# The place of three steps in an attention unit: the transposes of P, their copy, and a weight sum

## The diff under test

In TensorE's program the transposes of unit `u - 1` stand directly behind the scores of unit `u`, ahead of the first item instead of behind it. In VectorE's program the copy of the transposed unit `u - 1` moves from behind the scaling of unit `u` to ahead of the wait for the exponential of `u`, and the absolute sums move from that place to the end of the unit, behind the eviction of the first item.

```diff
@@ vector_program
             if u:
                 unit_evict(unit_items(u - 1)[1])
-            for n in ABS_AT[u]:
-                if ON_DVE[n]:
-                    abs_sum(n)
+            if u:
+                copy_t(u - 1)
             e.wait_ge(a_exp, u + 1)
             e.reciprocal(out=lsum[:, 4 + u % 4:5 + u % 4],
                          in_=lsum[:, u % 4:u % 4 + 1]).then_inc(v_rec)
             e.wait_ge(v_rec, u + 1)
             e.tensor_scalar_mul(out=part(pex, u % 2, 2048), in0=part(pex, u % 2, 2048),
                                 scalar1=lsum[:, 4 + u % 4:5 + u % 4]).then_inc(v_norm)
-            if u:
-                copy_t(u - 1)
             unit_evict(unit_items(u)[0])
+            for n in ABS_AT[u]:
+                if ON_DVE[n]:
+                    abs_sum(n)
@@ tensor_program
         for u in range(NU):
             scores(u)
-            item(unit_items(u)[0])
             if u:
                 transpose_p(u - 1)
+            item(unit_items(u)[0])
             item(unit_items(u)[1])
```

## The program it belongs to

```python
mod = (silu(c) @ wmod).reshape(B, 6, 1, -1)      # sa, ca, ga, sb, cb, gb
h = layernorm(x) * (1 + ca) + sa
q, k, v = h @ wq.T, h @ wk.T, h @ wv.T           # 16 heads of 128; rotary on q, k
att = softmax(q @ k.T / sqrt(128)) 
x = x + ga * ((att @ v) @ wo.T)
h = layernorm(x) * (1 + cb) + sb
def weight_quant(w):
    scale = 1.0 / clip(mean(abs(w)), 1e-5)
    return clip(round(w * scale), -1, 1) / scale
x = x + gb * bitlinear(silu(bitlinear(h, w1)) * bitlinear(h, w2), w3)
```

## Where the time went without the edit

| What | Before |
|---|---|
| Time, median of 3 (us) | 2925.0 (2920.7 to 2995.24) |
| The profiled execution's own time (us) | 2922.48 |
| Its span on the slowest core (us) | 2920.9 |
| TensorE matmul busy, share of the span | 2502.3 us, 86% |
| VectorE busy | 1889.1 us, 65% |
| ScalarE busy | 1448.4 us, 50% |
| GpSimd busy | 808.7 us, 28% |
| First and last scores matmul of attention start at (us) | 262.7 and 1285.3 |

### Profiler output for the unedited kernel

The page is one execution under the profiler, slowest core; times in us unless marked ns, Lnnn a source line. Parts: engine busy times, 40 slices in busy tenths (PEclk is TensorE's granted clock), DMA queues, the critical chain, the costliest instruction groups (busy, mean ns, idle before and its releaser), DMA issues.

```text
span 2920.9 us, 41019 instructions; the slowest of 8 cores (2894.6 to 2920.9 us)
## 1 busy us (share of the span) xinstructions
PE 2502.3 (86%) x14000; PEld 1239.4 (42%) x14000; DVE 1889.1 (65%) x2268; ACT 1448.4 (50%) x1773; POOL 808.7 (28%) x685
## 2 busy tenths in 40 slices
PE   0278898889989987669699999999999967799998
PEld 0234444445545544334344444444444432244443
DVE  4554667767767766658867777777777766654343
ACT  0123555555555554423566666666666645543432
POOL 1024555555656545600012222222222200000000
PEclk9989999999999999979899999999999978899999
DMA  9954777887787788653367767767777642264663
GB/s 181 210 143 104 189 193 214 218 209 211 201 213 198 204 231 218 132 145 126 116 227 227 229 226 235 228 229 217 221 234 235 223 153 73 87 191 143 214 202 115
DMA packets 155949, 552.25 MB, mean 189 GB/s; under 512 B 17360, under 2 KB 25168, under 8 KB 150112
## 3 DMA queue, kind: packets, MB, share of 16 engines
q1 hardware_dynamic: 136160, 465.73, 48.4%
q0 software_dynamic: 19584, 83.89, 17.5%
HBM read 612.71 MB, written 20.74 MB: 217 GB/s over the span
## 4 chain that ended last, share of the span: by engine, by line
DVE 27%; issue 20%; PE 19%; DMA 18%; ACT 11%; POOL 1%; another core or an unknown queue 1%; SPq 1%; DVEq 1%; ACTq 0%; POOLq 0%
DMA absr<-w 8%; ACT wld L1094 7%; DVE tern L822 6%; DMA wld<-w 6%; DVE nm L693 6%; PE PA L1348 5%; PE PC L1170 3%; DVE ptr L683 3%; PE PC L1177 3%; PE PC L1348 2%; PE PB L1348 2%; DVE qt L897 2%; DVE ubuf L866 2%; DVE hff L831 2%; DMA mring<-wmc 2%
## 5 line engine op out<-in xcount | busy, mean ns | idle before, releaser
L822 DVE TENSOR_SCALAR tern<-wld 128x1024 bf16<-128x1024 f32 x384 | 374.3, 995 | 481.1 <-ACT wld L1094 363.9
L1094 ACT ACTIVATE wld<-wld,cst,rws 128x1024 f32<-128x1024 f32 x384 | 462.0, 1233 | 214.4 <-DMA wld<-w 213.1
L1038 ACT ACTIVATE pex<-PA,nm 128x2048 bf16<-128x2048 f32 x128 | 252.1, 1969 | 443.3 <-DVE nm L696 425.7
L1310 PE MATMUL PA<-q,tern 128*128 128x512 bf16 x2048 | 449.8, 381 | 4.9 <-DVE du L797 4.9
L513 POOL TENSOR_TENSOR sqacc<-sqacc,ubuf 128x1024 f32<-128x1024 f32 x64 | 195.9, 3061 | 706.0 <-ACT ubuf L1103 706.0
L1177 PE MATMUL PC<-h_sb,wrg 128*128 128x512 bf16 x1536 | 354.4, 385 | 17.3 <-DMA wrg<-wk 9.6
L1348 PE MATMUL PA<-tern,hff 128*128 128x512 bf16 x1024 | 265.6, 419 | 62.2 <-ACT hff L1124 60.2
L693 DVE TENSOR_REDUCE nm<-PA 128x1 f32<-128x2048 f32 x128 | 291.8, 2280 | 34.9 <-PE PA L1227 34.9
L1310 PEld LDWEIGHTS PA<-q,tern 128*128 128x128 bf16 x2048 | 200.8, 98 | 248.7 <-issue 8.6
L1170 PE MATMUL PC<-wvb,h_sb 128*128 128x512 bf16 x1024 | 243.0, 394 | 18.0 <-DMA wvb<-wv 18.0
L1177 PEld LDWEIGHTS PC<-h_sb,wrg 128*128 128x128 bf16 x1536 | 151.5, 99 | 202.9 <-issue 30.4
(11 more groups left out here) (192 smaller groups left out, 3274.4 us busy)
## 6 DMA issues: line engine op xcount, KB each, us to landing
wld<-w SPq DMA_DIRECT2D x512, 512.0 KB, 5.1
absr<-w SPq DMA_DIRECT2D x256, 512.0 KB, 7.0
wrg<-wmr POOLq DMA_DIRECT2D x64, 512.0 KB, 11.0
mring<-wmc POOLq DMA_DIRECT2D x8, 2048.0 KB, 47.0
xrg<-x SPq DMA_DIRECT2D x16, 1024.0 KB, 12.1
wrg<-wk POOLq DMA_DIRECT2D x16, 512.0 KB, 10.3
wrg<-wq POOLq DMA_DIRECT2D x16, 512.0 KB, 12.7
wvb<-wv POOLq DMA_DIRECT2D x16, 512.0 KB, 7.6
```

Of the source, the lines that this page charges most:

```text
L822: e.tensor_scalar(out=part(tn, hf, 1024), in0=part(wld, ring_of(tau, hf) % 4, 1024), scalar1=MAGIC, scalar2=-1.0, op0=ALU.subtract, op1=AL ...
L1038: e.activation(out=part(pex, u % 2, 2048), in_=PA[:, :], func=AF.Exp, bias=nm[:, 4 + u % 4:5 + u % 4], scale=SCALE_S, accum_out=lsum[:, u ...
L1094: e.activation(out=part(wld, n % 4, 1024), in_=part(wld, n % 4, 1024), func=AF.Identity, scale=rws[:, col:col + 1], bias=cst[:, 2:3]).then ...
L1310: i = e.matmul(part(us[f % 2], th, 512), part(tn, kc, 128), q12[:, kc * OWN + th * 512:kc * OWN + (th + 1) * 512], start=(kc == 0), stop=( ...
```

## A guess before measuring

Attention was taken as bound by the exponential-to-exponential loop through VectorE and by TensorE's stream; gains of 17, 9 and 30 us less 18 us lost, about 38 us together, gave 2887 us, range 2855 to 2922.

## On the chip

The kernel now needs 0.95% less time.

| What | Before | After |
|---|---|---|
| Median time (us) | 2925.0 | 2894.17 (2892.84 to 2905.64, 5 runs) |
| Ratio to before, 95% interval | 1 | 0.9905 (0.9877 to 0.9934) |
| The profiled execution's own time (us) | 2922.48 | 2893.29 |
| Span on the slowest core (us) | 2920.9 | 2891.7 |
| Mean span of the 8 cores (us) | 2907.9 | 2881.2 |

By the ratio the change makes the kernel 0.95% faster, 27.8 us of 2925.0 (19 to 36 by the interval). In some executions one or both dies ran at a lower granted clock and took longer; those are left out of the ratio and of all comparisons here, though the median of 2925.0 us before counts one.

A forecast was written before the change was run, and what follows sets the result against it.

The forecast's parts named there:

- Two loops, TensorE near its limit where projections run: Attention: exponential-to-exponential loop through VectorE, 7.59 us in the last head; TensorE's stream about 92% busy, at most some 8% recoverable.
- About 30 us back and 18 us lost in the 96 units heavy with projections, net 12 us: PE-heavy attention units: perhaps 30 us of waits return; TensorE waiting for the scaling behind the scores costs 18 us.
- 9 us in the 18 units behind them: The 18 attention units before the last 14, with few projections: the shorter exponential loop gives 9 us.
- 17 us in the last 14 units, 1.3 us each: Attention units from 114 on, without sums: the exponential loop gets 1.3 us shorter each, 17 us together.
- The way to the other side, a sum straight before the maximum that pushes the time up: Attention: late weight chunks hold the sum, and TensorE pays about 0.6 us over 128 units, 77 less 26 us: 2976 us.
- The sums' waits for loads should shrink: VectorE's absolute sums in attention: load waits of 103.9 us should shrink, each sum starting over 3 us later.

## Looking back

### Why the prediction was right in direction and too large in size

The forecast was 38 us off 2925.0, to 2887 us. Measured were 27.8 us, at a median of 2894.17 us, inside the stated range of 2855 to 2922.

The main cause of the 27.8 us is the copy's new place. Before, VectorE copied the transposed P between scaling one unit and taking the maximum of the next, in the loop that runs from one exponential to the next; now it copies while ScalarE computes the exponential. With the copy alone put back behind the scaling, the other two moves kept, the kernel took 2931.5 and 2935.9 us, beside 2922.5 us of the kernel before on the same chip: no gain is left. The transposes right behind the scores (the turn), alone, gave a ratio to before of 1.0023 (0.9992 to 1.0054) and the sums' move alone 1.0043 (1.0023 to 1.0062), so neither makes the gain. With the early copy and only one of the two beside it, over half of the gain stays: 0.9925 without the turn, 0.9946 without the sums' move, against 0.9905 with all three. Not run was the copy's move without either of the others, so how much it gives by itself is not shown.

- **Two loops, TensorE near its limit where projections run: right.** The prediction said that little can come back there. TensorE's wait for the exponential before the scores, in heads 0 to 11, fell from 41.1 to 2.3 us (mean of 8 cores), and the stretch got only 10.5 of 767.2 us shorter: TensorE's own work and its other waits set the time now (95.7 busy us of 100 from 900 us on, on the slowest core). The loop from one exponential to the next was put at 7.59 us in the last head; that pair is an exception, and most are 6.99 us apart.
- **About 30 us back and 18 us lost in the 96 units heavy with projections, net 12 us: net right, 10.5, by luck, since both parts were put too small.** The loss named, the transposes waiting for the scaling, was 14.4 us in these units and 17.0 us over all. Two losses were not named: the projections of V wait 19.9 us for their weights instead of 10.3, and projections wait 14.3 us for ScalarE to free a bank instead of 1.2, since ScalarE now waits for loads (with VectorE's sums put back beside the exponential, ScalarE's own sums waited 6.3 us for loads in these units instead of 56.6, and this wait was gone). More came back than thought, 54 us (38.8 at the scores, 9.6 at the product with the values, 5.9 at the transposes). Less the three losses, 14.4, 9.6 and 13.1 us, that leaves about 17 us. TensorE's idle time in the stretch as a whole fell by 12.7 us (69.4 to 56.7, mean of 8 cores) and its recorded busy time rose by 2.3, which makes the 10.5; the other 4 us are new waits too short or rare to be told apart.
- **9 us in the 18 units behind them: right in size, 8.1, but by luck, with the wrong cause.** The prediction gave it to the shorter loop. But with the copy put back this stretch still took 142.0 us, as in the changed kernel, and with the sums put back it took 147.6 (one profiled execution each). Here VectorE waits for chunks of weights, 28.3 us before and 12.0 after, and the sums' later place is what pays.
- **17 us in the last 14 units, 1.3 us each: wrong, and the step that failed.** The term was the whole copy, about 1.3 us, as if nothing else stood as close to the maximum. But the scores run from the same exponential to the same maximum. Measured, 13 of these units went from 95.3 to 87.6 us, 0.6 us each. With four scores matmuls of 1.02 us the exponentials came 6.04 us apart instead of 6.99, 0.95 saved; with the scores at 1.86 us, at the lower clock, 6.87 us apart, 0.1 saved. The kernel before had the same slow scores, hidden behind the copy. In the first six of these units the scores also started late, behind the last projections: unit 118 took 6.96 to 7.33 us on the 8 cores, after 6.99. Only where other VectorE work held the maximum longer than the scores did, as in the last unit (10.65 to 9.46 us), did the whole copy, 1.2 us, come back. With TensorE kept busy by repeated transposes nearly all of the last seven units' scores took about 1 us, and units 120 to 126 took 37.3 instead of 38.8 us. This term is some 9 of the roughly 10 us by which 38 us was too much.
- **The way to the other side, a sum straight before the maximum that pushes the time up: real, but by another way, and covered.** The condition named, late chunks of weights that hold the sum, didn't hold: with the sums' move alone their waits for loads fell from 103.9 to 14.3 us. Even so that move cost 0.43% of the time, and 20 us in the first 96 units, where TensorE waited 39.2 us instead of 9.6 before the product with the values, for a bank that VectorE frees behind the sum and the next maximum. With the copy gone from the same loop the changed kernel had room for it: putting the sums back made units 0 to 96 only 2.2 us shorter, and the whole slower, 0.9946 of before against 0.9905. These two intervals overlap a little (0.9924 to 0.9934), so the worth of the sums' place beside the early copy is likely but not firm.
- **The sums' waits for loads should shrink: right, but part of them moved.** In 450 to 1250 us VectorE's fell from 103.9 to 24.6 us, and ScalarE's rose from 14.4 to 50.1.

### What to carry to other kernels

When a step is taken out of a loop, the loop gets shorter only down to the next path between the same two points: before you put the full duration down as the gain, find what else starts and ends there (here the scores, between the exponential and the maximum) and how long it takes at its slowest. A wait that a change removes from one engine may stand one step further on, before the next instruction or on the engine that shares the ring; so read the stretch's length and not the wait alone. Moves that gain nothing or lose by themselves, as the turn and the later sums here, may still help beside the one that pays (here that is likely, but not settled), so take a change apart by putting back one part at a time as well as by making one alone.

### What the runs showed of the hardware

- The lower TensorE clock can be there all along and cost nothing until something else is moved. Where TensorE had little to do, four scores matmuls took 1.02 us in some units and 1.86 us in the next, before and after the change; from unit 120 to unit 126 the granted clock was 0.81 of full speed before and 0.82 after (mean of the 8 cores), a mix of its two levels of 1.2 and 2.4 GHz. In the changed kernel scores of 1.86 us came after TensorE had been idle for 3.30 us, but scores of 1.79 us after 2.00 us, and others of 1.02 us after 3.20 us; so the idle time just ahead doesn't tell by itself which clock the scores meet.
- Extra transposes in those idle times brought the scores back to about 1 us, and saved 1.5 us in the six units to 126. The Trainium skill says of this, in "TensorE: Matmul & The Clock Gate", section "What's actually happening": "the default state is throttled, and activity releases the throttle." The run agrees with the second half: with the transposes done two or three times, the granted clock from unit 120 to unit 126 rose from 0.82 to 0.95 (mean of the 8 cores), and nearly all of the last seven units' scores took 0.8 to 1.03 us. The price was as clear: in the units that still had a projection behind the transposes, six units took 43.9 us instead of 39.3.
